# A four-layer block on one core: the state-space mixer written out without a loop, and its products reordered where the channel unit changes

**Trace summary.** How to read it: one execution, slowest core, us unless ns; L and a number is a source line. 1 busy time by engine, 2 the same in 40 slices (tenths; PEclk the granted TensorE clock), 3 DMA queues, 4 the chain that set the end, 5 groups by cost and what they waited for, 6 DMA issues and landing times. The chain is left out here.

```text
span 2283.3 us, 35195 instructions
## 1 busy us (share of the span) xinstructions
PE 2109.0 (92%) x10968; PEld 1645.1 (72%) x10968; DVE 1667.0 (73%) x2864; ACT 1443.2 (63%) x2823; POOL 1130.3 (50%) x976
## 2 busy tenths in 40 slices
PE   8999886899999999999999999999999999999868
PEld 4666575687777777777777777777777777777645
DVE  4777584677876787678768877877787778777766
ACT  1566524676667666766676677666766776677631
POOL 3545140455545564555465546564645465545531
PEclk9899997899999999999999999999999999999979
DMA  4000001312122212221222122212121222121110
GB/s 157 1 0 0 23 29 41 97 59 81 47 87 79 68 42 87 84 70 40 87 79 70 57 78 70 70 62 74 70 70 62 74 70 75 56 74 57 46 36 37
DMA packets 72231, 140.67 MB, mean 62 GB/s; under 512 B 34450, under 2 KB 35474, under 8 KB 67827
## 3 DMA queue, kind: packets, MB, share of 16 engines
q1 hardware_dynamic: 72050, 138.44, 18.4%
HBM read 134.74 MB, written 3.67 MB: 61 GB/s over the span
## 5 line engine op out<-in xcount | busy, mean ns | idle before, releaser
L92 PE MATMUL p_out<-w_out,yT 128*128 128x512 f32 x1536 | 391.5, 406 | 44.9 <-DVE yT L1452 38.7
L92 PEld LDWEIGHTS p_out<-w_out,yT 128*128 128x128 f32 x1536 | 298.1, 196 | 121.0 <-DVE yT L1452 43.4
L92 PE MATMUL p_mix<-x_high,w_x 128*128 128x512 f32 x1024 | 381.8, 434 | 1.4 <-DVE x_low L1028 1.4
L1607 POOL TENSOR_TENSOR wq_t<-wq_t,cb 128x1024 f32<-128x1024 f32 x128 | 325.2, 2541 | 108.5 <-DVE cb L1497 96.0
L764 DVE SCALAR_TENSOR_TENSOR conv<-p_mix,unit_small,conv 128x511 f32<-128x511 f32 (+2 forms) x384 | 287.3, 748 | 96.7 <-ACT conv L744 87.6
L92 PE MATMUL p_gate<-w_gate,x_high 128*128 128x512 f32 x1024 | 342.1, 416 | 13.7 <-POOL w_gate L1574 13.7
L1379 ACT ACTIVATE wq_t<-wq_t,minus_cum 128x128 f32<-128x128 f32 x1024 | 313.9, 389 | 1.4
L752 ACT ACTIVATE x_channels<-conv 128x512 f32<-128x512 f32 x128 | 80.6, 630 | 266.4 <-DVE conv L764 265.7
L1452 DVE TENSOR_TENSOR yT<-p_flip,yT 128x512 fp32r<-128x512 f32 x128 | 88.4, 691 | 216.0 <-ACT yT L1358 216.0
L1321 PEld LDWEIGHTS p_intra<-x_dt,wq_t 128*128 128x128 f32 x2048 | 241.1, 192 | 2.4
L1321 PE MATMUL p_intra<-x_dt,wq_t 128*128 128x64 f32 x2048 | 242.6, 272 | 0.0
(11 more groups left out here) (228 smaller groups left out, 4179.4 us busy)
## 6 DMA issues: line engine op xcount, KB each, us to landing
cum_all<-cum_rows SPq DMA_DIRECT2D x128, 512.0 KB, 3.7
w_staged<-in_w_gate SPq DMA_DIRECT2D x16, 1024.0 KB, 5.8
w_raw_tiles<-in_w_x SPq DMA_DIRECT2D x64, 256.0 KB, 3.7
w_staged<-in_w_out SPq DMA_DIRECT2D x16, 1024.0 KB, 4.8
w_raw_tiles<-in_w_bc SPq DMA_DIRECT2D x16, 256.0 KB, 2.9
x<-in_x SPq DMA_DIRECT2D x1, 2048.0 KB, 17.4
out<-z SPq DMA_DIRECT2D x8, 256.0 KB, 2.0
wqkv<-in_wqkv SPq DMA_DIRECT2D x4, 384.0 KB, 6.3
```

The source lines that it names most:

```text
L92: last = pe.matmul(dst, left[a](k), right[b](k), start=k == 0 and n_ == 0, stop=stop and k == tiles - 1 and n_ == 2)
L1607: pool.tensor_tensor(decay[:, k % 2], decay[:, k % 2], cb[:, c].unsqueeze(1).to_broadcast([P, UNIT_HEADS, P]), ALU.mult).then_inc(decay_do ...
```

**Timings so far.**

- median of 3 runs: 2282.54 us
- profiled execution, its own time: 2285.04 us
- span of its profile: 2283.3 us
- mixer, first gate product to the last: about 404 to 2183 us
- TensorE busy, from 400 to 2185 us: 1694.84 of 1785 us
- VectorE busy, same stretch: 1350.81 us
- ScalarE busy, same stretch: 1238.59 us
- GpSimd busy, same stretch: 964.31 us
- granted TensorE clock, same stretch: 0.98
- granted clock from 850 to 860 us, a change of group: 0.79
- granted clock from 985 to 995 us, after a change of unit within a group: 0.83

**Reference program.**

```python
proj = x @ in_proj_w.T                       # gate (8192), xBC (8192 + 2*8*128), dt (128)
xBC  = silu(causal_conv(xBC, 4 taps) + conv_b)
hs, Bm, Cm = split(xBC)                      # 128 heads x 64; 8 groups x 128 states, twice
y    = ssd(hs, -exp(A_log), Bm, Cm, D, softplus(dt + dt_bias))
       # within a chunk: (C B^T * decay) @ (dt * x); across chunks: C @ state; plus D * x
g    = y * silu(gate)
g    = g * rsqrt(mean over each group of 1024 channels of g*g + eps) * norm_w
out  = g @ out_w.T
```

**Change tried.** The loop over groups 1 to 6 is replaced by six written-out bodies on each engine. In the first step of a unit TensorE no longer begins with the flip of x and the gate product: it flips the last y of the unit before, projects the first tile, flips x, projects a further tile where there is one, makes the output product, and the gate product comes last. In the last step of a unit the output product of the step before comes behind the scores. The orders of the other engines follow: ScalarE takes the decay exponentials of a unit's first step at the end of the step before and the late SiLU of the last tile behind the emptying of y; VectorE sums the output behind y in the last step, and splits the output weights in two pairs, before and behind y of the first step; GpSimd multiplies the skip term behind the decay in the first step. The number of products and of element operations is unchanged. Runs of removed lines are cut in the diff.

```diff
             if back:
-                return 2 * s + (1 if isinstance(s, int) and s == GROUPS * STEPS - 1 else 2)
-            return 0 if isinstance(s, int) and s == 0 else 2 * s - 1
+                return 2 * s + (1 if k % CHUNKS == CHUNKS - 1 else 2)
+            if k % CHUNKS == 0:
+                return 0 if isinstance(s, int) and s == 0 else 2 * s
+            return 2 * s - 1
         def groups(eng, body):
-            body(0, True, False)
-            with eng.Fori(1, GROUPS - 1) as g:
-                body(g, False, False)
-            body(GROUPS - 1, False, True)
+            for g in range(GROUPS):
...
+                def first_flip(g, k, first):
+                    pe.wait_ge(conv_done, len(PLAN.first) if first and k == 0 else
+                               PLAN.ready(g, k - 1, ("x", UT - 1, k % CHUNKS // CPS)))
+                    flip_x(g, k)
+                def project_gate(g, k, cols):
+                    if k % CHUNKS == 0:
+                        pe.wait_ge(gate_split, g * 2 + k // CHUNKS + 1)
+                    wait(pe, sg_done, step(g, k))
+                    split_product(pe, p_gate[:], [lambda kk, x=x: x[:, kk, cols] for x in (x_high, x_low)],
+                                  [lambda kk, i=i: wg[:, i, kk] for i in range(2)], KT).then_inc(gate_done, 1)
                 def group(g, first, last):
                     for k in range(STEPS):
                         s = step(g, k)
                         cols = slice(c * P, (c + 1) * P)
                         events = PLAN.events(g, k, last)
...
+                        before = None if first and k == 0 else (g if k else g - 1, (k - 1) % STEPS)
+                        convs = [(i, e) for i, (e, _, _) in enumerate(events) if e[0] != "cb"]
+                        def conv_event(i, e):
+                            pe.wait_ge(*PLAN.emptied(g, k, i, freed))
+                            front.project(pe, e, PLAN.parity(k, i), g * 2 + half + 1, g + 1)
+                        if c == CPS:
+                            first_flip(g, k, first)
                         if half == 0:
-                            e, fill, _ = events[0]
                             bank = PLAN.parity(k, 0)
                             pe.wait_ge(*PLAN.emptied(g, k, 0, freed))
                             pe.transpose(p_mix[:, bank, 0:P], BC[:, 0, cols], ident[:])
                             pe.matmul(p_mix[:, bank, P:2 * P], BC[:, 0, cols], BC[:, 1, cols],
                                       start=True, stop=True).then_inc(mix_done, 1)
                         if c == 0:
...
+                            if before:
+                                flip_y(*before)
+                            conv_event(*convs[0])
+                            first_flip(g, k, first)
+                            for i, e in convs[1:]:
+                                conv_event(i, e)
+                            if before:
+                                project_out(*before)
+                            project_gate(g, k, cols)
+                        else:
+                            project_gate(g, k, cols)
+                            flip_y(*before)
+                            if carries(c):
+                                pe.wait_ge(state_done, n_feeds(g, k))
+                                wait(pe, carried_done, n_carries(g, k))
+                                pe.matmul(p_inter[:], BC[:, 1, cols], state[:].rearrange("p h e -> p (h e)"),
+                                          start=True, stop=True).then_inc(inter_done, 1)
+                            for i, e in convs:
+                                conv_event(i, e)
+                            if c < CHUNKS - 1:
+                                project_out(*before)
...
+                        if c == CHUNKS - 1:
+                            project_out(*before)
...
+                def square_y(g, k):
...
-                def group(g, first, last):
+                def group_exps(g):
                     act.wait_ge(logs_done, g * 4 + 4)
-                    wait(act, y_sum, step(g, 0))
+                    wait(act, carried_done, n_carries(g, 0))
                     act.activation(exps[:].rearrange("p a c h -> p (a c h)"), logs[:].rearrange("p a c h -> p (a c h)"),
                                    ACT.Exp).then_inc(exps_done, 1)
+                def decay_exps(s, k):
+                    half, c = divmod(k, CHUNKS)
+                    act.wait_ge(arg_done, s + 1)
+                    for h in range(UNIT_HEADS):
+                        head = half * UNIT_HEADS + h
+                        m = act.activation(decay[:, k % 2, h], decay[:, k % 2, h], ACT.Exp, bias=neg[:, c, head:head + 1])
+                    m.then_inc(exp_done, 1)
+                def silu_gate(g, k):
+                    s = step(g, k)
+                    act.wait_ge(gate_done, s + 1)
+                    wait(act, y_done, s)
+                    act.activation(sg[:], p_gate[:], ACT.Silu).then_inc(sg_done, 1)
+                group_exps(0)
+                decay_exps(0, 0)
+                def group(g, first, last):
                     for k in range(STEPS):
                         half, c = divmod(k, CHUNKS)
                         s = step(g, k)
...
+                        before = None if first and k == 0 else (g if k else g - 1, (k - 1) % STEPS)
                         target = 1 - half if c >= CPS else half
                         convs = [(i, e) for i, e in enumerate(PLAN.events(g, k, last)) if e[0][0] != "cb"]
-                        for i, (e, fill, index) in convs:
+                        def first_tap(i, e, fill, index):
                             if e[0] == "x" and c == CPS:
                                 act.wait_ge(in_small[target], (g + half) * 16 + 16)
                             if e == ("bc", 0, 0):
                                 act.wait_ge(front.in_bc, g * 16 + 32)
                             front.last_tap(act, e, fill, index, PLAN.parity(k, i), PLAN.conv_parity(k, e), target)
-                        for i, (e, fill, index) in convs:
+                        if c == 0:
+                            if before:
+                                empty_y(*before)
+                                late = [e for e in PLAN.events(*before, False) if e[0][0] != "cb"]
+                                for e, _, index in late:
+                                    front.activate(act, e, index, PLAN.conv_parity(before[1], e))
+                                square_y(*before)
+                            empty_x(g, k)
+                            for i, e in convs:
+                                first_tap(i, *e)
+                            front.activate(act, convs[0][1][0], convs[0][1][2], PLAN.conv_parity(k, convs[0][1][0]))
+                            wait(act, out_done, s)
+                            out_high_part(g * 2 + half, half)
+                            if half:
+                                keep_half(*before)
+                            for i, (e, _, index) in convs[1:]:
+                                front.activate(act, e, index, PLAN.conv_parity(k, e))
+                            silu_gate(g, k)
+                            empty_x(g, k + 1)
+                            continue
+                        decay_exps(s, k)
+                        if c == CPS:
+                            empty_x(g, k)
+                        silu_gate(g, k)
+                        empty_y(*before)
+                        square_y(*before)
+                        if c == CHUNKS - 1 and not (last and half):
+                            gate_high_part(g * 2 + half + 1)
+                        for i, e in convs:
+                            first_tap(i, *e)
+                        if c == CHUNKS - 1:
+                            if half and not last:
+                                group_exps(g + 1)
+                            if not (last and half):
+                                decay_exps(s + 1, (k + 1) % STEPS)
+                            if not half:
+                                keep_half(*before)
+                            continue
+                        for i, (e, _, index) in convs:
                             front.activate(act, e, index, PLAN.conv_parity(k, e))
-                        if not (first and k == 0) and before[1] < CHUNKS:
+                        if before[1] < CHUNKS:
                             keep_half(*before)
                         if (k + 1) % CPS:
                             empty_x(g, k + 1)
-                        if c == 0:
-                            wait(act, out_done, s)
-                            out_high_part(g * 2 + half, half)
                 groups(act, group)
                 empty_y(GROUPS - 1, STEPS - 1)
+                square_y(GROUPS - 1, STEPS - 1)
...
-                def out_low_part(unit, half):
-                    for j in range(UT):
+                def out_low_part(unit, half, tiles):
+                    for j in tiles:
```

(77 more changed lines are left out.)

**Effect.** Run time went down by 2.2%.

The changed kernel takes 2232.03 us, the median of 4 runs (2228.94 to 2233.75), against 2281.44 us for the kernel before beside it: 49.4 us less, a ratio of 0.9784 (95% interval 0.9771 to 0.9797). The prediction was 2214 us with a range of 2190 to 2245: the direction held and the time lies in the range, but a quarter of the 68 us did not come.

What follows compares the result with a forecast made beforehand. TensorE was taken to bound the mixer, through idle time and the lower clock after it. Gains 43 + 49 + 3 = 95 us, less 8 x 2.5 and 7 x 1, give 68 us: 2214 us, range 2190 to 2245.

Steps and rivals of the forecast that it cites:

- Nearly all of some 6 us at each of seven changes of group goes, less 1 us of new wait: TensorE's stops and slow gate product at changes of group: about 43 us gained, less 7 x 1 for new waits after.
- The loop's share: The loop's turn shows as 13.5 us of issue wait over five; at the change into the loop other waits cost nearly the same.
- Within a group 49 us are lost and 2.5 us remain at each of eight: Changes of unit within a group: flip of y and output product lose about 6 us each, 49; 8 x 2.5 remain.
- The head of the mixer: The mixer's very first gate wait of 5.0 us shrinks by some 3 us.
- The strongest way to the other side: Longer straight code starves engines of instructions: two stops in each of six groups, 6 us each, 72 us; 2290 us.

**Why the prediction was right on the side and 18 us short.**

The main cause of the measured gain: at each change of group TensorE's gap, with the slow clock behind it, was cut down by three things together: no stop of the loop, the gate product put after its weights are ready, and an output product to cover the wait for y. Before, TensorE stood 2.27 and 1.32 us, or 2.92 and 0.69, and then ran a gate product at half speed; after, it stands 1.71 to 1.73 us at six of the seven changes and the clock stays up (at one it stands 1.99 us and two pairs of matmuls behind it run slow). Between marks in the fifth steps of the units, a stretch across a change of group fell from 119.4 to 113.4 us, and the seven together by 37.7 of 52.6 us gained in the profiled executions. Over one group (225.87 to 218.52 us) 4.5 of 7.35 us were not idle time at all but the same matmuls running faster.

The loop's part does nothing alone: written out and otherwise unchanged, the kernel took 2285.03 us against 2279.84 for the one before. The other two parts were not run alone, but each of the three was taken out of the changed kernel. With the loop put back into the changed kernel it took 2266.83 us, with the last output product back ahead of the scores 2266.14 us, and with the gate product back at the head of the unit 2284.45 us, against 2232.03 for the changed kernel. The three losses, 34.8, 34.1 and 52.4 us, sum to 121 us where the whole gain is 49: each part left out brings back a gap and the slow clock, so their worths cannot be added. The kernel before took 2281.44 us beside the changed kernel and 2279.84 beside these, so a loss of this kind is good to some 2 us. And the 52.4 us hold more than the gate product's place: the gate product waited 29.9 us for its weights, but the next ones also 8.7 us for a SiLU and the scores 10.7 us for the decay, in orders of the other engines made for the late gate product.

Point by point:

- **"Nearly all of some 6 us at each of seven changes of group goes, less 1 us of new wait."** The mechanism was right: the gate product went from 1.22 us for a pair of matmuls to 0.62. The size, 43 - 7 = 36 us against 37.7 measured, agrees in part by luck. The 1 us of new wait was meant for the output product in the unit's second step, which waited 1.12 to 1.17 us at each of the seven: it waits no more, which is 7.9 of the 37.7 us. At the change itself, where all was forecast to be covered, a wait of 1.71 us or more for y is left, and it gave about 30 us of the 43.
- **The loop's share.** The prediction said that the change into the loop, without a turn, cost nearly the same through other waits. The run with only the loop written out bears this out: the 2.92 us stop became a wait of 0.88 us for the last channels and 2.59 us for the gate weights, and the stretches across stayed, 833.0 against 832.9 us. What it did not foresee is that the loop costs far more once the order is tight: with it put back VectorE stood 4.23 us at its turn, TensorE waited 2.11 us more for y's low part, and 34.8 us were lost.
- **"Within a group 49 us are lost and 2.5 us remain at each of eight": this step failed.** It made 29 us of gain; the stretches within gave 8.8. The split of the output weights did not become cheaper by being cut in two but dearer: 3.45 and 4.38 us for the pairs, 7.8 together, where the four pieces took 6.45 us before, as more of it now runs beside GpSimd; the cast of the B and C weights just ahead of it grew from 0.76 to 3.05 us in the same way. The pair ahead of y (3.45 us) holds up y, and the flip waits 1.19 us in the unit's second step; the pair behind y (4.38 us) holds up the output product, 1.81 us; the flip at the unit's start waits 1.0 to 1.2 us for y, where it waited 1.2 us for the emptying of x; and the flip in the third step waits 0.9 us more. That is about 5 us of idle time at each, where there were 4.4 before (1.17 and 3.24) and I had left 2.5; only the slow clock behind the longest gap mostly went. With most of this split left out the kernel took 2210.96 us, 21.1 less, which is about the missing 20. With all four pieces behind y it took 2242.24 us: the cut itself is worth 10 us. What the slower cast costs by itself was not run.
- **The head of the mixer** gave 8.0 us instead of 3: besides the first gate wait (4.95 us), a wait of 3.47 us ahead of the first output product fell to 0.38. **The tail** lost 1.9 us, within the 132.2 to 137.2 us that it takes over the traces.
- **The strongest way to the other side**, straight code starving the engines, did not come about. The kernel with only the loop written out takes the same time for its stretches (833.0 against 832.9 us across, 847.7 against 850.6 within), and what the trace calls "issue" ahead of an output product (3.37 us there) moves with the split of the output weights: 0.78 us with most of the split left out, 1.81 in the changed kernel, 3.37 with all of it behind y. In each of the three the product starts 0.1 us after VectorE has made the low part of the flipped y, which comes behind the split. I had read the 3.3 us of that name as a want of instructions; it was a wait for work. The 5 us that the written-out kernel lost stay open, so a small cost of the longer code is not excluded.

Sum: 37.7 + 8.8 + 8.0 - 1.9 = 52.6 us between the profiled spans, 49.4 between the medians; the forecast was 36 + 29 + 3 = 68.

On the clock: in the kernel before, the gap of 2.27 and 1.32 us was followed by matmuls at half speed (granted 1.2 instead of 2.4 GHz), and so was one of 2.84 us in the run with the gate product first, 1.05 us for a pair against 0.62; the gaps of 1.71 us in the changed kernel were not. A gap's length alone does not decide it: the gaps of 1.8 us ahead of the output product within a group were followed by a product of 4.40 and 4.58 us in two groups and of 2.96 to 3.00 us in four. The Trainium skill, "TensorE: Matmul & The Clock Gate", Part 1, puts it so that the throttled state is the default and activity releases it. The traces agree: the granted clock was 0.79 around a change of group before, and 1.00 over a whole group after. Over the whole mixer (397 to 2196 us before, 397 to 2144 after) TensorE's busy time fell from 1702.80 to 1678.51 us for the same products, 24.3 of 52 us.

On the loop: the stops at the five turns, 13.5 us in all on TensorE, 12.7 on VectorE and 10.4 on ScalarE in the kernel before, and 21.8 on VectorE with the loop put back (4.23 us at one turn), are absent in the written-out kernels. Each engine makes its own, at its own place in the order. The Trainium skill, "Runtime: NRT & Kernel Launch", Instruction fetch mechanics, says that a taken branch breaks the sequential prefetch and, where its target is not in the window already fetched, that a fetch has to end first; the traces agree in the stop, but do not show its cause.

**What to carry to other kernels.**

Where several waits end close together at one seam, taking one away shows only the next: write down, for each, the time at which it would end alone, and plan for all of them. Here, with one of the three left out, the other two brought 14 us at most, and once nothing. A loop is cheap while something else holds the seam anyway, and dear once the order around it is tight. And work that is cut in two and put on either side of a result is not hidden: if its engine is the one that makes the result, it delays first the result and then what comes behind, and moving it can lay it beside another engine's work that slows it.

**What the runs showed of the hardware that I had not expected.**

VectorE's time for the same instructions depends on what GpSimd does beside it. The same 64 pieces of the output weights' split and the same 16 casts of the B and C weights (min, median and max in ns, first and last start), before and after:

```profile
L1423 DVE SCALAR_TENSOR_TENSOR w_out<-w_staged,unit_small,w_out x64: 739/742/2883, 420.4 to 2109.0; 128x512 fp32r<-128x512 f32 x64
...
L776 DVE CAST w_bc<-w_raw_tiles x16: 414/420/423, 302.7 to 1876.7; 128x512 fp32r<-128x512 f32 x16
```

```profile
L1485 DVE SCALAR_TENSOR_TENSOR w_out<-w_staged,unit_small,w_out x64: 736/1527/2932, 411.5 to 2053.9; 128x512 fp32r<-128x512 f32 x64
...
L776 DVE CAST w_bc<-w_raw_tiles x16: 415/1264/1870, 304.4 to 1828.0; 128x512 fp32r<-128x512 f32 x16
```

The medians went from 742 to 1527 ns and from 420 to 1264 ns where the new order laid them beside GpSimd's products. In the changed kernel a pair of the split's pieces takes 1.41 us at a change of group, with no instruction of GpSimd beside it, and 3.45 us within a group, with GpSimd busy throughout:

```profile
952.69 3.14 POOL L788 TENSOR_TENSOR w_bc<-w_raw_tiles,w_bc 128x512 fp32r<-128x512 f32 x2
952.93 3.45 DVE L1485 SCALAR_TENSOR_TENSOR w_out<-w_staged,unit_small,w_out 128x512 fp32r<-128x512 f32 x2
...
1068.44 1.41 DVE L1485 SCALAR_TENSOR_TENSOR w_out<-w_staged,unit_small,w_out 128x512 fp32r<-128x512 f32 x2
```

VectorE's busy time in the mixer rose from 1359.90 to 1409.01 us for the same instructions: 49 us, of which only what stands ahead of y or of the output product can have cost anything. The time lost hardly depends on the width of the instruction. With most of the split left out, the shortest piece is one of 8 columns, 215 ns:

```profile
L1486 DVE SCALAR_TENSOR_TENSOR w_out<-w_staged,unit_small,w_out x64: 215/1002/2446, 410.3 to 2036.7; 128x512 fp32r<-128x512 f32 x32, 128x8 fp32r<-128x8 f32 x32
```

Yet two such pieces took 2.46 us beside GpSimd ahead of y and 3.36 behind it, some 2.0 and 2.9 us more than two of the shortest; for the full pairs, 3.45 and 4.38 us against 1.41, it is 2.0 and 3.0. The Trainium skill, "SBUF — State Buffer", "SBUF: two separate sides", says that VectorE's instructions with two inputs in SBUF or in a faster mode and GpSimd's hold one shared pair of ports in turn, each for its whole length. These rows agree: a small instruction loses as long as a large one.
